# An edge stage on one core: transposed one-hots and destination blocks made two steps ahead, row one-hots moved behind the sums' additions

### What is the reference?

```python
e = jax.nn.leaky_relu(a_src[src] + a_dst[dst], negative_slope=0.2)
e_max = jax.ops.segment_max(e, dst, num_segments=M)
ee = jnp.exp(e - e_max[dst])
denom = jax.ops.segment_sum(ee, dst, num_segments=M)
alpha = ee / (denom[dst] + 1e-16)
msg = h[src] * alpha[:, :, None]
agg = jax.ops.segment_sum(msg, dst, num_segments=M).reshape(M, HEADS * NUM_EXPERTS) + b_gat
...
for ei in range(NUM_EXPERTS):
    hh = jax.nn.gelu(x @ W1[ei] + b1[ei], approximate=False)
    out = out + g[..., None] * (hh @ W2[ei] + b2[ei])
```

### Which lines change?

`one_hots` is split. Its second half, `lookups`, copies the destination blocks of a step (`td_now`) and makes its transposed one-hots (`hot_t`); it now runs two steps ahead of its use, and waits until TensorE has read the buffer it overwrites (`s_gd`). Its first half, which makes the row one-hots `hot`, stays one step ahead. Both move from the beginning of VectorE's step to the place between `add_up` and the moving of the expert's outputs. TensorE gets one more wait, for the scores of its step (`s_ev`), before it writes destination values.

```diff
-                        def one_hots(e, n, loads):
+                        def one_hots(e, n):
 
                             V.tensor_tensor(hot[:, half(e), :], iota[:, :].unsqueeze(1).to_broadcast([P, STEP, P]),
                                             gat_dlo[:, bass.ds(n * STEP, STEP)].unsqueeze(2).to_broadcast([P, STEP, P]), ALU.is_equal)
+
+                        def lookups(e, n, loads):
+
                             V.tensor_copy(td_now[:, e % 2, :, :, :], td_slot[:, :, :, bass.ds(n * STEP, STEP)])
                             dve.wait_ge(s_row[e % 2], loads)
                             V.tensor_scalar(hot_t[:, half(e), :].rearrange("p k r -> p (k r)"), drow[:, e % 2, :], pidx[:, 0:1],
...
-                        one_hots(0, 0, 16)
+                        for e in range(2):
+                            lookups(e, e, 16)
+                        one_hots(0, 0)
                         scores(0, 0, 16)
...
-                                if not last_step:
-                                    dve.wait_ge(s_mm, g * NE + (e + 1))
-                                    one_hots(e + 1, g * NE + (e + 1), g * 32 + 16 * ((e + 1) // 2 + 1))
                                 dve.wait_ge(s_ee, g * NE + (e + 1))
...
                                     add_up(g * NE + (e - 1), g * NE + (e + 1))
+                                if not last_step:
+                                    one_hots(e + 1, g * NE + (e + 1))
+                                if not (final and e >= NE - 2):
+                                    dve.wait_ge(s_gd, g * NE + (e + 1))
+                                    lookups(e, g * NE + (e + 2), g * 32 + 16 * (e // 2 + 2))
                                 dve.wait_ge(s_free, g * NE + (e + 1))
...
                                         if m == 0:
                                             pe.wait_ge(s_hot, g * NE + (e + 2))
+                                            pe.wait_ge(s_ev, g * NE + (e + 1))
                                         dst_values(e + 1, share(STEP, m))
```

### What did one profiled run look like?

The page is one execution under the profiler, slowest core; times in us unless marked ns, Lnnn a source line. Parts: engine busy times, 40 slices in busy tenths (PEclk is TensorE's granted clock), DMA queues, the critical chain, the costliest instruction groups (busy, mean ns, idle before and its releaser), DMA issues. The chain is left out here.

```text
span 2292.8 us, 31344 instructions
## 1 busy us (share of the span) xinstructions
PE 1684.8 (73%) x6888; PEld 1045.7 (46%) x6888; DVE 1179.4 (51%) x3397; ACT 799.1 (35%) x2226; POOL 1122.8 (49%) x1141
## 2 busy tenths in 40 slices
PE   0557777777688656888888880378988898855998
PEld 0345544444343354666666660233333333323776
DVE  6766555555443542343334438745555555565434
ACT  0089988888244442222222223220000000003231
POOL 1577777777500007645545512257777777740000
PEclk9799999999989657999999995676565656556999
DMA  4133333333300004121112215033333333321000
GB/s 138 45 105 106 105 104 105 105 104 104 85 20 0 1 20 120 46 64 44 45 45 63 46 26 240 30 102 105 105 105 105 105 104 104 105 55 46 12 23 22
DMA packets 89568, 172.87 MB, mean 75 GB/s; under 512 B 29879, under 2 KB 53032, under 8 KB 89512
## 3 DMA queue, kind: packets, MB, share of 16 engines
q0 software_dynamic: 49280, 113.04, 18.4%
q1 hardware_dynamic: 40232, 59.23, 7.6%
HBM read 148.59 MB, written 23.60 MB: 75 GB/s over the span
## 5 line engine op out<-in xcount | busy, mean ns | idle before, releaser
L771 POOL DMA_INDIRECT mp_rows<-rows_table,mp_idx x840 | 809.0, 963 | 325.8 <-issue 278.4
L819 PE MATMUL mp_ps<-mp_rows,mp_hot 128*128 128x257 f32 x1680 | 731.0, 537 | 221.0 <-DMA mp_rows<-rows_table,mp_idx 164.6
L819 PEld LDWEIGHTS mp_ps<-mp_rows,mp_hot 128*128 128x128 f32 x1680 | 333.0, 239 | 608.0 <-DMA mp_rows<-rows_table,mp_idx 403.8
L803 DVE TENSOR_TENSOR acc<-acc,mp_ps 128x257 f32 x840 | 355.6, 423 | 349.1 <-PE mp_ps L819 193.0
L1334 POOL DMA_INDIRECT gat_gs<-gat_src_table,gat_ix x280 | 272.2, 972 | 225.8 <-ACT gat_ix L1341 144.4
L789 DVE TENSOR_SCALAR mp_hot<-iota,mp_drel 128x128 f32<-128x128 f32 x864 | 211.3, 307 | 125.4 <-issue 120.2
L746 ACT COPY mp_drel<-slot_dst 128x3 f32 (+1 forms) x280 | 52.0, 186 | 534.4 <-PE mp_ps L819 453.9
L1489 PE MATMUL ex_ps<-gat_ht,H 128*128 (+1 forms) x640 | 205.3, 468 | 17.1 <-DMA ex_b<-in_L_ffn_b 16.8
L1502 PE MATMUL ex_ps<-ex_w,ex_hh 128*128 128x256 f32 x800 | 199.2, 393 | 13.2 <-ACT ex_hh L1352 13.2
L1352 ACT ACTIVATE ex_hh<-ex_ps,ex_b 128x640 f32<-128x640 f32 x80 | 63.4, 793 | 345.0 <-PE ex_ps L1489 345.0
L1502 PEld LDWEIGHTS ex_ps<-ex_w,ex_hh 128*128 128x128 f32 x800 | 145.1, 191 | 31.0 <-issue 12.1
(11 more groups left out here) (369 smaller groups left out, 1716.4 us busy)
## 6 DMA issues: line engine op xcount, KB each, us to landing
mp_rows<-rows_table,mp_idx POOLq DMA_INDIRECT x840, 2.7
expert_outputs<-ex_yo SPq DMA_DIRECT2D x20, 640.0 KB, 3.0
gat_yst<-expert_outputs SPq DMA_DIRECT2D x4, 2560.0 KB, 24.0
gat_drow<-gat_dst_rows SPq DMA_DIRECT2D x20, 448.0 KB, 3.7
gat_gs<-gat_src_table,gat_ix POOLq DMA_INDIRECT x280, 2.4
rows_table<-H SPq DMA_DIRECT2D x5, 640.0 KB, 4.0
rows_table<-lin_out SPq DMA_DIRECT2D x5, 640.0 KB, 3.2
X<-in_x SPq DMA_DIRECT2D x1, 3072.0 KB
```

The costliest lines, as they stand in the source:

```text
L771: pool.indirect_dma_start(out=rows[:, k, 0:D], out_offset=None, in_=rows_d, in_offset=bass.IndirectOffsetOnAxis(ap=idx[:, k:k + 1], axis=0 ...
L803: last = nc.vector.tensor_tensor(to, to, ps[:, (u % 2) * UNIT + k, 0:RW], ALU.add)
L819: last = nc.tensor.matmul(ps[:, (u % 2) * UNIT + k, 0:RW], hot[:, u * UNIT + k, :], rows[:, u * UNIT + k, :], start=True, stop=True)
```

### What were the times without the change?

| what | value |
|---|---|
| median of 3 runs | 2291.68 us (2290.13 to 2294.92) |
| the profiled execution's own time | 2294.63 us |
| span of its trace | 2292.8 us |
| PE / PEld busy in the span | 1684.8 us (73%) / 1045.7 us (46%) |
| DVE / ACT / POOL busy in the span | 1179.4 us (51%) / 799.1 us (35%) / 1122.8 us (49%) |
| `L1489` first expert layer, PE x640 | 205.3 us busy, 468 ns each |
| `L1502` second expert layer, PE x800 | 199.2 us busy, 393 ns each |
| `L1403` adding of slot sums, DVE x280 | 49.1 us busy, 175 ns each, 120.3 us idle before it |

### Did it help?

Slower: a run takes 1.5% more time than it did.

| | before | after |
|---|---|---|
| median | 2292.51 us (2290.13 to 2294.92, 4 runs) | 2326.07 us (2325.06 to 2327.4, 4 runs) |
| ratio, 95% interval | | 1.0148 (1.0136 to 1.016) |
| span of the trace | 2292.8 us | 2325.6 us |
| start of the first step to start of the last | 474.65 us (878.08 to 1352.73) | 507.41 us (878.65 to 1386.06) |

The kernel became 33.6 us slower, and the 19 steps up to the last account for 507.41 - 474.65 = 32.8 us of it. The loss lies in the steps themselves.

A forecast was written before the change was run, and what follows sets the result against it. The prediction took VectorE's chain up to the additions, then the first output tile's move, to bound each edge-stage step. A mean delay of 0.65 us over 19 steps, 12 us on 2291.7 us, gave 2304 us, range 2293 to 2314 us.

The forecast's parts named there:

- The removed wait is not worth anything, because the wait for the additions grows by as much.: TensorE, edge-stage steps: the 2.37 us first-layer wait goes, but the 0.84 us wait before the slot sums grows about as much.
- The one-hots leave a place that was free.: VectorE made the one-hots from 1129.44 to 1132.29 while awaiting the exponential, ended 1132.37; that time becomes idle.
- The 2.85 us of one-hots, now behind the last addition and ahead of the first output tile's move, delay the third output tile by 0.8 us, 0.65 us as a mean.: First tile's move ends at 1146.88; TensorE needs its buffer, so the third tile starts about 1146.95 instead of 1146.15.
- Nineteen such steps make 12 us.: Edge stage: the mean delay of 0.65 us over 19 steps adds 12 us to 2291.7 us, giving 2304 us.
- The forecast's strongest way to a faster kernel: If TensorE's order ends most steps, up to 0.8 us each, 15 us over 19, gives 2277 us; faster by over 0.2%: 0.08.

### Why was the prediction wrong?

The main cause of the slower time is TensorE's clock. In an ordinary step the change merges two waits of TensorE, 2.1 to 2.4 us in the first expert layer and up to 1.1 us before the slot sums, into one wait of 2.9 to 3.9 us before the slot sums. Behind it the granted clock is 0.50 in place of 1.00, just where the length of the step is decided, and in most steps an output tile takes 3.76 us in place of 1.97. Filling that wait with seven extra matmuls a step, with VectorE's order left as the change has it, brought the kernel from 2326.07 us (ratio to before 1.0148) to 2295.56 us (1.0011). In the traces, steps 1 to 18 (the first and the last of the 20, steps 0 and 19, left out) take 451.4 us before, 484.4 us with the change and 454.1 us with the filling. Of the 33.0 us that the change adds to these steps, 30.3 are thus taken away by keeping TensorE busy, and 2.7 are left for everything else.

The forecast was 2304 us, 12 us above the time before, with a range up to 2314 us. Slower was right, but the kernel became 33.6 us slower. The forecast rested on four steps.

**The removed wait is not worth anything, because the wait for the additions grows by as much.** Right: TensorE's waits for the one-hots and the additions were 61.0 us before and 63.7 us after in the stage, and the slot sums still begin about 16.1 us into an ordinary step. The chain of first layer, GELU, exponential, messages and 14 additions starts no earlier.

**The one-hots leave a place that was free.** Right: VectorE now idles 3.00 us before the messages, waiting for the exponential, in a step of the changed kernel. In the two steps in which VectorE's loop turns back the place was not free, as said below.

**The 2.85 us of one-hots, now behind the last addition and ahead of the first output tile's move, delay the third output tile by 0.8 us, 0.65 us as a mean.** Right in kind, but visible only once the clock is kept up: with the wait filled, TensorE waits 0.49 us for the move, and an ordinary step takes 25.12 us; with the row one-hots put back at the head of VectorE's step as well, 24.45 us. That is 0.67 us for the forecast 0.8. In the kernel as changed the slow second output tile covers it. That 0.67 lies so near to the mean of 0.65 is luck: the mean was to be 0.8 less what some steps get back, and what they get back comes on top of the 0.67, as the sum below shows.

**Nineteen such steps make 12 us.** This is the step that failed: it carried the cost of the one-hots' new place over the stage and gave the joined wait before the slot sums no price of its own. A wait that is moved and made longer was taken for a wait that is only moved. The lower clock behind it costs 1.7 us a step in the mean, 30.3 us over the 18 steps, two and a half times the forecast change. The trace of before held the warning twice. In six of its sixteen ordinary steps the wait of 2.1 to 2.4 us in the first layer was followed by matmuls at the lower clock (a group of 8 that takes 2.40 us took 3.4 to 4.1), but ahead of the second layer, where some time was to spare: such a step took 24.8 to 25.0 us in place of 24.0 to 24.7. The forecast named this lower clock, as time that the change would give back, and did not ask where it would fall next. After the change the clock falls at the slot sums in every one of the 18 steps. The plainer warning is the last step of before. It makes no one-hots for a next step, so it has no wait in the first layer and one long wait before the slot sums, just as steps 1 to 18 have after the change:

```profile
1368.85 0.37 PE L1472 MATMUL gat_acc<-gat_parts,gat_hot 128*128 128x20 bf16 x9 [3.89 <-DVE gat_sums L1403]
1369.08 2.89 PE L1502 MATMUL ex_ps<-ex_w,ex_hh 128*128 128x256 f32 x8
```

The output tile behind it took 2.89 us in place of 1.97, at a mean granted clock of 0.66, while VectorE, ScalarE and GpSimd had nothing running (1369.08 to 1371.97).

The same sum also left out the two steps in which VectorE's loop turns back, 29.4 and 29.2 us long before. Behind the additions the one-hots no longer follow the turn's idle time, and with the wait filled these steps took 26.5 us each. That gives back 5.6 us. The 16 ordinary steps took 392.9 us before, 401.1 us with the wait filled, and 391.2 us with the row one-hots put back as well. The place thus costs them 9.9 us, 0.62 us each in the mean, and apart from it they gain 1.6 us, most of it in the six that no longer run at the lower clock in the first layer; 9.9 - 5.6 - 1.6 = 2.7 us is what is left of everything but the clock.

The forecast's strongest way to a faster kernel, that most steps end by TensorE's own order and the removed wait counts, fell: even with the wait filled and the row one-hots put back, the kernel took 2293.08 us, a ratio to before of 1.0001 (0.9991 to 1.0011), with ordinary steps of 24.45 us.

Two rivals were that the new place of the one-hots by itself makes the steps longer, and that VectorE's writing of one-hots slows the output tile beside it through the memory. Both were ruled out as the main cause by putting the row one-hots alone back at the head of the step. The kernel then took 2331.88 us; the wait of 3.39 us and the output tile of 3.76 us stayed, with VectorE's row one-hots out of their way. And with the wait filled, the tile took 1.97 us although VectorE wrote one-hots all through it.

The Trainium skill bears on this in its page "TensorE: Matmul & The Clock Gate", section "HAM oscillation — how this bites in real kernels": it tells of a kernel in which every wait for data lets the clock be lowered again, so that each tile behind a wait starts slow. The traces here agree, with 3.76 us for a tile behind the joined wait and 1.97 us for a tile of the same shape behind the filled one. What made the clock fall after some of the shorter waits of before and not after others was not tried.

### What carries over to other kernels?

When a change takes a wait of TensorE away at one place, find where it comes back, how long it is there in one piece, and what runs behind it: two waits of 2.3 and 0.9 us, of which the longer had slack behind it, cost less here than one of 3.4 us ahead of the matmuls that end the step. A wait that cannot be removed is a place for work that must be done anyway; one-hots made while the exponential was awaited were free in ordinary steps, and behind the additions they cost 0.67 us a step. Look in the trace of before for a step that already waits as the change will make all of them wait: here the last one did. Compare the mean duration of unchanged matmuls before and after (393 and 454 ns here) before looking at any wait.

### What did the runs show of the hardware?

- The granted clock fell in every joined wait of 2.90 to 4.63 us in steps 1 to 18 of the changed kernel, or up to 1.5 us behind its end, and the next output tiles took up to 3.76 us in place of 1.97. After waits of 2.1 to 2.4 us in the kernel before it fell in six of sixteen ordinary steps.
- With seven extra matmuls (3.19 us) ahead of the same point no tile behind it ran at the lower clock, although a wait of up to 1.74 us was left. With more work the changed kernel was 30 us faster. With the row one-hots put back as well, waits of 3.59 and 3.54 us were left in two steps, and behind these the tiles took 3.76 and 3.09 us.
- A 128x256 f32 matmul shows as two records here, and took about 445 ns: 12 of them are 24 records and 5.34 us.
- VectorE stood 3.75 to 3.86 us without a wait that the profile shows where its loop turned back, in two steps of the kernels that make the row one-hots at the head of the step. What it does there was not tried.
